# Cross-layer network: the half-filled last tile stacked as low over high, and the kinds of the slots dealt anew

### What does this kernel compute?

```python
def _cin(x, Ws, bs):                       # x: (2048, 39, 16) fp32; three W of (fan_in, 128)
    h, outs = x, []
    for i, (W, b) in enumerate(zip(Ws, bs)):
        Wr = W.reshape(39, h.shape[1], 128)
        z = jnp.einsum('bfd,bgd->bfgd', x, h)
        cur = jax.nn.relu(jnp.einsum('bfgd,fgl->bld', z, Wr) + b[None, :, None])
        if i != 2:
            h, direct = cur[:, :64], cur[:, 64:]
        else:
            direct = cur
        outs.append(direct)
    return jnp.concatenate(outs, axis=1).sum(-1)
```

### What does the change do?

The kinds of the slots are dealt anew: 10 plain fp32 tiles a block where there were 9, 9 V tiles for 10, and 28 P tiles as before. The last tile of L1 and L2 (one half filled) gets its 64 rows of weights in both halves. For it VectorE or GpSimd writes z - z_h in a second instruction over rows 0 to 63 of z_h, so that low lies over high, and TensorE does two passes (w_h and w_l, over 128 rows) with the low parts. LATE goes from 2 to 1 and RELU_L0 from 6 to 5.

```diff
--- before.py
+++ after.py
L420 PEld LDWEIGHTS acc<-z_l,w_h 128*128 128x128 f32 x2048 | 385.5, 188 | 194.7 <-issue 114.1 <-POOL z_l L616 10.8 -22,10 +22,10 L420 PEld LDWEIGHTS acc<-z_l,w_h 128*128 128x128 f32 x2048 | 385.5, 188 | 194.7 <-issue 114.1 <-POOL z_l L616 10.8
-L1_PRODUCTS = [("V",), ("P",), ("P",), ("P", "P"), ("V",), ("F", "P"), ("P", "F")]
-L0_PRODUCTS = [("V",), ("P",), ("P", "F")]
-L2A_PRODUCTS = [("P",), ("V",), ("P", "F"), ("P",), ("F", "P")]
-L2B_PRODUCTS = [("V",), ("P", "P")]
+L1_PRODUCTS = [("V",), ("F", "P"), ("P",), ("P", "P"), ("V",), ("P", "F"), ("P",)]
+L0_PRODUCTS = [("P",), ("F", "P"), ("V",)]
+L2A_PRODUCTS = [("P",), ("F", "P"), ("P", "P"), ("F", "P")]
+L2B_PRODUCTS = [("V",), ("P",), ("V",)]
 PLACES = 3
 ZH_RING = 6
 ZL_RING = 4
L420 PEld LDWEIGHTS acc<-z_l,w_h 128*128 128x128 f32 x2048 | 385.5, 188 | 194.7 <-issue 114.1 <-POOL z_l L616 10.8 -36,11 +36,11 L420 PEld LDWEIGHTS acc<-z_l,w_h 128*128 128x128 f32 x2048 | 385.5, 188 | 194.7 <-issue 114.1 <-POOL z_l L616 10.8
 RELU_L1 = 4
 RELU_L2 = 5
-RELU_L0 = 6
+RELU_L0 = 5
 X_F_AT = 8
 SUM_AFTER = 8
-LATE = 2
+LATE = 1
 PAIR_ROWS = 59
L420 PEld LDWEIGHTS acc<-z_l,w_h 128*128 128x128 f32 x2048 | 385.5, 188 | 194.7 <-issue 114.1 <-POOL z_l L616 10.8 -272,6 +272,10 L420 PEld LDWEIGHTS acc<-z_l,w_h 128*128 128x128 f32 x2048 | 385.5, 188 | 194.7 <-issue 114.1 <-POOL z_l L616 10.8
         def k_rows(s, t):
             return 128 if s.layer else P0
+        def stacked(s, t):
+            return s.layer > 0 and t == T1 - 1
         def lay_out(queue, b, par):
L420 PEld LDWEIGHTS acc<-z_l,w_h 128*128 128x128 f32 x2048 | 385.5, 188 | 194.7 <-issue 114.1 <-POOL z_l L616 10.8 -306,10 +310,13 L420 PEld LDWEIGHTS acc<-z_l,w_h 128*128 128x128 f32 x2048 | 385.5, 188 | 194.7 <-issue 114.1 <-POOL z_l L616 10.8
         def load_w(queue, n):
             w, done = [None, w1_d, w2_d][n], [None, w1_loaded, w2_loaded][n]
             for to, at in enumerate((0, 3, 2, 1)):
-                queue.dma_start(staged[n][QUARTER * to:QUARTER * (to + 1), :, :],
-                                w[QUARTER * at:QUARTER * (at + 1), :, :]).then_inc(done, 16)
+                queue.dma_start(staged[n][QUARTER * to:QUARTER * (to + 1), 0:T1 - 1, :],
+                                w[QUARTER * at:QUARTER * (at + 1), 0:T1 - 1, :]).then_inc(done, 16)
+            for half in range(2):
+                queue.dma_start(staged[n][H * half:H * half + H, T1 - 1:, :], w[0:H, T1 - 1:, :]).then_inc(done, 16)
         def sp_period(sp, p):
             first, last = p.known and p.v == 0, p.known and p.v == NBLK - 1
L420 PEld LDWEIGHTS acc<-z_l,w_h 128*128 128x128 f32 x2048 | 385.5, 188 | 194.7 <-issue 114.1 <-POOL z_l L616 10.8 -400,7 +407,10 L420 PEld LDWEIGHTS acc<-z_l,w_h 128*128 128x128 f32 x2048 | 385.5, 188 | 194.7 <-issue 114.1 <-POOL z_l L616 10.8
                 return m
             slot = s.high
             pe.wait_ge(zh_made, upto(p, pos, SPLIT))
+            m = None
             for j, t in enumerate(s.tiles):
+                if stacked(s, t):
+                    continue
                 k, w = k_rows(s, t), SPLIT_TILES[s.layer].index(t)
                 for part in (w_h, w_l):
                     m = nc.tensor.matmul(a[:, :], part[s.layer][0:k, w, :], z_h[0:k, slot, j, :],
L420 PEld LDWEIGHTS acc<-z_l,w_h 128*128 128x128 f32 x2048 | 385.5, 188 | 194.7 <-issue 114.1 <-POOL z_l L616 10.8 -417,6 +427,10 L420 PEld LDWEIGHTS acc<-z_l,w_h 128*128 128x128 f32 x2048 | 385.5, 188 | 194.7 <-issue 114.1 <-POOL z_l L616 10.8
                 pe.wait_ge(zl_pool, upto(p, pos, POOLS))
             for j, t in enumerate(s.tiles):
                 k, w = k_rows(s, t), SPLIT_TILES[s.layer].index(t)
+                if stacked(s, t):
+                    nc.tensor.matmul(a[:, :], w_h[s.layer][:, w, :], z_h[:, s.high, j, :], start=False, stop=False)
+                    m = nc.tensor.matmul(a[:, :], w_l[s.layer][:, w, :], z_h[:, s.high, j, :], start=False, stop=stop)
+                    continue
                 m = nc.tensor.matmul(a[:, :], w_h[s.layer][0:k, w, :], z_l[0:k, slot, j, :],
                                      start=False, stop=stop and t == s.tiles[-1])
             m.then_inc(contracted, done)
L420 PEld LDWEIGHTS acc<-z_l,w_h 128*128 128x128 f32 x2048 | 385.5, 188 | 194.7 <-issue 114.1 <-POOL z_l L616 10.8 -475,7 +489,7 L420 PEld LDWEIGHTS acc<-z_l,w_h 128*128 128x128 f32 x2048 | 385.5, 188 | 194.7 <-issue 114.1 <-POOL z_l L616 10.8
             if n == 0:
                 act.wait_ge(w0_summed, 1)
             else:
-                act.wait_ge([w1_loaded, w2_loaded][n - 1], 64)
+                act.wait_ge([w1_loaded, w2_loaded][n - 1], 96)
             for to, tiles in ((w_f[n], WHOLE_TILES[n]), (w_h[n], SPLIT_TILES[n])):
                 at = 0
                 for lo, hi in runs(tiles):
L420 PEld LDWEIGHTS acc<-z_l,w_h 128*128 128x128 f32 x2048 | 385.5, 188 | 194.7 <-issue 114.1 <-POOL z_l L616 10.8 -612,9 +626,11 L420 PEld LDWEIGHTS acc<-z_l,w_h 128*128 128x128 f32 x2048 | 385.5, 188 | 194.7 <-issue 114.1 <-POOL z_l L616 10.8
             if had:
                 eng.wait_ge(contracted, upto(*had))
             hi, lo = s.high, s.low
-            n, r = len(s.tiles), rows_of(s)
-            engine.tensor_tensor(z_l[0:r, lo, 0:n, :], z_of(s)[0:r, 0:n, :], z_h[0:r, hi, 0:n, :],
-                                 ALU.subtract).then_inc(done, 1)
+            n, r = len([t for t in s.tiles if not stacked(s, t)]), rows_of(s)
+            m = engine.tensor_tensor(z_l[0:r, lo, 0:n, :], z_of(s)[0:r, 0:n, :], z_h[0:r, hi, 0:n, :], ALU.subtract)
+            if n < len(s.tiles):
+                m = engine.tensor_tensor(z_h[0:H, hi, n, :], z_of(s)[0:H, n, :], z_h[0:H, hi, n, :], ALU.subtract)
+            m.then_inc(done, 1)
         def dve_split_w(dve, n):
             dve.wait_ge(w_high, n + 1)
```

### What does the profiler show before the change?

One profiled execution on the slowest core, in us unless ns is written; L12 is line 12 of the kernel. 1 busy time (PEld: TensorE's weight loads), 2 busy tenths in 40 slices (PEclk: granted clock), 3 DMA queues, 4 the chain that ended last, 5 costly groups with the idle time before them and its releaser, 6 DMA issues.

```text
span 2313.4 us, 36128 instructions
## 1 busy us (share of the span) xinstructions
PE 2238.5 (97%) x8448; PEld 1579.7 (68%) x8448; DVE 2145.2 (93%) x1480; ACT 1575.1 (68%) x1740; POOL 2127.7 (92%) x900
## 2 busy tenths in 40 slices
PE   3799999999999999999999999999999999999998
PEld 2477677677677667677767777776776777776775
DVE  3799999999999999999999999999999999999997
ACT  3576776677677677676677667767776776776775
POOL 2699999999999999999999999999999999999997
PEclk9999999999999999999999999999999999999999
DMA  9899998787887887877877877878878878878870
GB/s 212 197 236 228 209 223 215 204 220 206 208 221 202 209 224 200 214 217 204 219 210 210 212 212 207 215 206 211 215 210 206 220 205 206 218 206 211 214 197 2
DMA packets 104696, 477.87 MB, mean 207 GB/s; under 512 B 40344, under 2 KB 41982, under 8 KB 55976
## 3 DMA queue, kind: packets, MB, share of 16 engines
q1 hardware_dynamic: 102532, 476.85, 80.5%
q10 hardware_dynamic: 2148, 0.84, 0.1%
HBM read 475.50 MB, written 15.91 MB: 212 GB/s over the span
## 4 chain that ended last, share of the span: by engine, by line
PE 42%; POOL 16%; DVE 14%; issue 13%; ACT 10%; DMA 2%; DVEq 1%; SPq 1%; POOLq 0%; ACTq 0%
PE acc L406 21%; POOL z_l L616 16%; PE acc L420 12%; PE acc L398 9%; DVE z L606 9%; ACT z_h L499 7%; DVE z_psum L606 3%; ACT h L513 2%; DVE z_l L616 1%; DVE y_sum L636 1%; DMA x_g<-x_pairs 1%; DMA x_pairs<-in_x_t 1%; ACT h L504 1%; ACT direct L517 0%; SPq L284 0%
## 5 line engine op out<-in xcount | busy, mean ns | idle before, releaser
L616 POOL TENSOR_TENSOR z_l<-z,z_h 128x1024 fp32r<-128x1024 f32 (+1 forms) x896 | 2127.5, 2410 | 181.4 <-ACT z_h L499 179.4
L499 ACT ACTIVATE z_h<-z 128x1024 fp32r<-128x1024 f32 (+1 forms) x896 | 935.7, 1058 | 640.3 <-DVE z L606 627.1
L606 DVE TENSOR_TENSOR z<-x_bc,h 128x2048 f32<-128x2048 f32 (+1 forms) x640 | 1176.3, 1854 | 43.7 <-POOL z_l L616 29.5
L406 PE MATMUL acc<-z_h,w_h 128*128 128x512 f32 (+1 forms) x2432 | 973.7, 400 | 64.3 <-ACT z_h L499 60.5
L406 PE MATMUL acc<-z_h,w_l 128*128 128x512 f32 (+1 forms) x2432 | 963.6, 396 | 0.0
L420 PE MATMUL acc<-z_l,w_h 128*128 128x512 f32 (+1 forms) x2432 | 865.7, 450 | 4.2 <-POOL z_l L616 1.7
L420 PEld LDWEIGHTS acc<-z_l,w_h 128*128 128x128 f32 (+1 forms) x2432 | 453.0, 188 | 260.4 <-issue 144.7
L406 PEld LDWEIGHTS acc<-z_h,w_h 128*128 128x128 f32 (+1 forms) x2432 | 458.5, 189 | 209.4 <-issue 52.0
L398 PE MATMUL acc<-z,w_f 128*128 128x512 f32 (+1 forms) x1152 | 546.4, 592 | 3.1 <-DVE z L606 3.1
L406 PEld LDWEIGHTS acc<-z_h,w_l 128*128 128x128 f32 (+1 forms) x2432 | 459.1, 189 | 105.2
L616 DVE TENSOR_TENSOR z_l<-z_psum,z_h 128x1024 fp32r<-128x1024 f32 (+1 forms) x320 | 390.7, 1221 | 37.4 <-ACT z_h L499 33.7
(11 more groups left out here) (11 smaller groups left out, 59.7 us busy)
## 6 DMA issues: line engine op xcount, KB each, us to landing
x_bc<-x_halves SPq DMA_DIRECT2D x640, 256.0 KB, 10.3
x_bc<-x_halves SPq DMA_DIRECT2D x320, 512.0 KB, 13.8
x_g<-x_pairs SPq DMA_DIRECT2D x64, 1638.0 KB
x_f<-x_pairs SPq DMA_DIRECT2D x64, 234.0 KB
x_pairs<-in_x_t SPq DMA_DIRECT2D x64, 78.0 KB
x_halves<-in_x_t SPq DMA_DIRECT2D x64, 40.0 KB
x_pairs<-in_x_t SPq DMA_DIRECT2D x64, 40.0 KB
x_bc<-in_W SPq DMA_DIRECT2D x8, 320.0 KB, 23.7
```

Of the source, the lines that this page charges most:

```text
L406: m = nc.tensor.matmul(a[:, :], part[s.layer][0:k, w, :], z_h[0:k, slot, j, :], start=t == 0 and part is w_h, stop=False)
L499: nc.scalar.activation(z_h[0:r, slot, 0:n, :], z_of(s)[0:r, 0:n, :], ACT.Copy).then_inc(zh_made, 1)
L606: nc.vector.tensor_tensor(out, in0, in1, ALU.mult).then_inc(z_made, len(mine))
L616: engine.tensor_tensor(z_l[0:r, lo, 0:n, :], z_of(s)[0:r, 0:n, :], z_h[0:r, hi, 0:n, :], ALU.subtract).then_inc(done, 1)
```

### How fast was the old version?

| | |
|---|---|
| time, median of 3 | 2314.52 us |
| profiled execution, its own time | 2315.24 us |
| its span | 2313.4 us |
| PE busy | 2238.5 us (97%), 8448 matmul records |
| DVE busy | 2145.2 us (93%), 1480 |
| POOL busy | 2127.7 us (92%), 900 |
| ACT busy | 1575.1 us (68%), 1740 |
| granted TensorE clock, mean | 0.997 |
| chain that ended last | PE 42%, POOL 16%, DVE 14%, issue 13%, ACT 10% |

### What was expected?

The prediction took TensorE to bound the kernel: -0.30 us a block times 64 gave -19 us, of which 4 us were taken back for waits on GpSimd, so 2299 us, with 2286 to 2323 to hold 8 times in 10.

### Faster or slower?

The kernel now needs 2.6% less time.

The kernel after takes 2255.83 us (median of 4 runs, 2249.36 to 2259.26) against 2313.67 us before, now the median of 4 runs (2312.45 to 2318.1): a ratio of 0.9743, 95% interval 0.9716 to 0.9771, or 58 us less. (In the diff above the lines that begin with L420 are not code; each marks where the next piece of the diff begins.) From the starts of the reductions into y_sum, one a block, a block took (2014.74 - 157.63) / 53 = 35.04 us before and takes (2002.94 - 159.14) / 54 = 34.14 us after; 64 times the difference is 58 us, so the whole gain is in the steady blocks.

The account below looks back on a forecast made before the run.

Parts of the forecast that it names:

- TensorE bounds the kernel: Steady part, 100 to 800 us: TensorE busy 695.29 of 700 us, VectorE 667.27, GpSimd 663.89; a block takes 35.04 us.
- its matmuls shrink by 0.30 us a block: TensorE: two passes fewer, -0.47 us, and one tile from three passes to plain fp32, +0.16; times 64, -19 us.
- VectorE saves 0.4 us a block: VectorE saves one tile's low part, about half of 1220 ns, and pays for a second instruction in L2's last slot.
- under 0.1 us: GpSimd, last slot of L1: becoming two instructions adds under 0.1 us; near 33.3 us a block, below TensorE's 34.0.
- I expect part of the gain to be eaten: L2A's five GpSimd slots and LATE 1's earlier wait for low parts take 4 us of the 19 us gain.
- some 0.8 us a block: TensorE's waits before the change: what a 35.04 us block holds beyond 34.3 us of matmuls.
- the shorter lag: LATE 1: TensorE waits for the low part one slot earlier; a GpSimd slot is 2.41 us, TensorE's six passes 1.4.
- GpSimd's five slots nearly in a row in L2A: New L2A: GpSimd gets five slots nearly in a row, 12.05 us against TensorE's 10.4.
- its way to 2340 us: Strongest way to slower: TensorE waits 0.7 us more a block, mostly in L2A; -19 us becomes +26; slower by over 0.3%: 0.18.

### Why was the prediction right about the matmuls and wrong about the waits?

The lag is the number of slots that TensorE goes ahead before it multiplies the low part of a slot. The low part is made by GpSimd in a P slot and by VectorE in a V slot; a plain fp32 slot (F) has none.

**The main cause.** The kernel is 58 us faster (2313.67 to 2255.83 us) because TensorE's matmuls got 0.31 us a block shorter (20 us) and its waits fell from 0.70 to 0.11 us a block (38 us). The waits went by the new deal of the slots' kinds and the lag of one slot together, and by neither alone. With the new deal alone on the kernel before, it took 2370.09 us; with the lag of one slot and the earlier relu alone, 2333.78 us; the kernel after with the lag back at two slots, 2374.31 us. The kernel before waited 0.46 us a block for ScalarE in L1 and 0.30 us for GpSimd at L0's end. Each of the two alone makes both go, but puts others in their place: the deal 1.07 us at L0's start and 0.45 us at L2A's last slot, the lag some 1.0 us for GpSimd in L1. Together they have none of these but 0.1 us at L0's start.

- **Right: TensorE bounds the kernel, and its matmuls shrink by 0.30 us a block.** Two passes fewer and one tile from three passes to plain fp32 gave 0.31 us by the traces. After, TensorE shows no break from 800 to 2200 us.
- **Right: VectorE saves 0.4 us a block.** Its low parts went from 390.7 to 323.2 + 43.1 = 366.3 us, 0.38 us a block; all of its work went from 2145.2 to 2126.1 us, 0.30 us. **Slightly off: GpSimd's second instruction, "under 0.1 us".** The two take 1289 + 1275 = 2564 ns in the records where one took 2411 ns. The records overlap by some 0.04 us; by the starts it is 2.48 us where it was 2.37 us, 0.11 us more. Neither is what moved the time.
- **Wrong, and the step that failed: "I expect part of the gain to be eaten".** The sum took TensorE's waits as given ("some 0.8 us a block"; its own 35.04 less 34.3 is 0.74, and the starts give 0.70) and added 4 us to them for the shorter lag and for GpSimd's five slots nearly in a row in L2A. They had to be read as something that the new order sets: 38 us of 58 came from there. The forecast of 2299 us, and the low end of 2286 us, had no room for it; the matmuls alone give about 2294 us (2313.67 less 20).
- **Wrong: that a shorter lag can only cost, by GpSimd's lateness.** With the old deal it does: 19 us slower, with a wait of 0.86 us a block for GpSimd in L1. There L1 and L0 end in a plain fp32 slot, where TensorE catches up whatever the lag is. With the new deal both end in a P or V slot, so the lag postpones the layer's end, its relu and the accumulator that the next layer needs. From L1's last pass to L0's first it takes 2.60 us for the relu; with the lag of one, ten passes of TensorE (2.33 us) lie between and cover it but for 0.1 us, with a lag of two only four, and TensorE waits 1.52 us. The lag of two also holds the z_h slots longer: ScalarE rounds L2A's last slot into the z_h of the slot three before it, GpSimd comes later, and TensorE waits 0.45 us more. With the lag at two and the layers' ends moved forward the kernel took 2332.47 us, 42 of the 118 us back. Of the 1.37 us of waits a block that it still has, 0.91 us stand at L0's start: 0.47 us for two passes that the lag still moves behind it, 0.33 us for a relu that ScalarE begins later, and 0.1 us as with the lag of one. The other 0.46 us stand at L2A's last slot. This split is read from the trace; no run took its parts away one by one. One slot of z_h fewer at the lag of one, where no slot is reused so soon, left the time as it was (2258.45 us).
- **Missed: what the new deal of L1 does.** It puts a plain fp32 pair behind the first V slot, so that TensorE has 1.72 us of work while GpSimd, at 2.41 us a slot against TensorE's 1.4, makes its low parts. With L1's old deal put back (no stacking, lag of one, the same matmuls) the kernel went from 2273.54 to 2338.5 us, and a wait of about 1.0 us a block for GpSimd stood in L1. (The old deal of L1 also ends it in a plain fp32 slot; the wait stands before that, ahead of a low pass between the PP pair and F.) The forecast looked at L2A instead, where GpSimd got more slots; its way to 2340 us, TensorE waiting 0.7 us more a block there, did not come: in the whole kernel after, the loads for low passes waited 6.5 us for GpSimd. L2A has such a wait only with the new deal and the lag of two (0.45 us a block), the reverse of what was feared.
- **The stacking is the smaller part.** Without it the kernel takes 2273.54 us, so it is 18 of the 58 us (22 by the block times); two passes at 0.2333 us would be 30. It puts a last tile's passes behind its low part, and some 0.1 us a block is waited at L0's start.
- **No part at all: the earlier relu of L0.** At its old place the kernel takes 2254.84 us.

### What carries over to other kernels?

When the bounding engine has a few per cent of waits, and a change alters the order of the work, those waits are a term of the sum in their own right; find which producer each one names and ask what the new order puts in front of it. A software lag has two sides: it hides a late producer, and it postpones the end of each accumulation and the release of every buffer; so count the passes that are left between the end of one accumulation and the start of the next (ten against four here). A lag can't be judged apart from what kind of slot ends the accumulation, and two tuned settings that each lose alone can win together. Work that needs nothing of the slow producer is worth most right where that producer has just had a row of slots; and slots that share one buffer are best kept apart over the seams of the stages too (5.05 us of idle GpSimd a block, in a kernel where two V slots met between two layers).

### What did the runs show of the hardware?

GpSimd's subtraction over two 128x512 tiles took 2.41 us, VectorE's 1.22 us with the product in PSUM, 1.98 times less. The Trainium skill, in "GPSIMD Engine Reference", section "Elementwise — side-by-side cycle accounting", has 4497 against 2293 ns for an add of 2048 fp32 elements, 1.96 times; the ratio in the trace agrees, at half as many elements. Halving the tile does not quite halve the time on either engine: 1289 ns on GpSimd for 512 elements, 691 ns on VectorE. A plain fp32 tile, at 0.86 us, is 3.7 passes of fp32r at 0.2333 us; so a tile in three passes costs TensorE 0.16 us less, but it also costs a rounding (0.53 us of ScalarE, half of 1057 ns) and a low part (1.2 us of GpSimd), and near the balance of the three engines these have to be counted too.
